# A hybrid state-space and local-attention block with its residual kept transposed and its projections in plain fp32

**Profiler page.** One profiled execution on the slowest core, in us unless ns is written; L12 is line 12 of the kernel. 1 busy time (PEld: TensorE's weight loads), 2 busy tenths in 40 slices (PEclk: granted clock), 3 DMA queues, 4 the chain that ended last, 5 costly groups with the idle time before them and its releaser, 6 DMA issues.

```text
span 248.1 us, 6206 instructions; the slowest of 8 cores (246.1 to 248.1 us)
## 1 busy us (share of the span) xinstructions
PE 220.7 (89%) x2082; PEld 172.1 (69%) x2082; DVE 183.0 (74%) x469; ACT 175.2 (71%) x538; POOL 147.4 (59%) x172
## 2 busy tenths in 40 slices
PE   0799889689999799999999999999999899979690
PEld 0367656267877578877788798878888598667370
DVE  6258989999998979599727767669858975834523
ACT  2076425358874899977999899969998599784120
POOL 0223565967877778899926685638735684541201
PEclk9999999999999999999999999999999999999977
DMA  5960121101010010000330000200010030100000
GB/s 144 275 205 1 37 93 42 42 3 36 11 24 0 1 44 1 3 4 16 88 91 3 0 4 0 46 3 21 4 42 4 21 87 3 40 6 3 21 0 21
DMA packets 7649, 9.25 MB, mean 37 GB/s; under 512 B 776, under 2 KB 5442, under 8 KB 7618
## 3 DMA queue, kind: packets, MB, share of 16 engines
q1 hardware_dynamic: 7460, 8.79, 13.5%
q10 hardware_dynamic: 158, 0.07, 0.1%
HBM read 4.66 MB, written 0.52 MB: 21 GB/s over the span
## 4 chain that ended last, share of the span: by engine, by line
PE 70%; DVE 17%; issue 4%; ACT 3%; POOL 2%; DMA 2%; POOLq 0%; DVEq 0%; ACTq 0%
PE shared L858 10%; PE shared L879 6%; PE shared L608 5%; PE shared L732 5%; PE shared L865 5%; PE shared L888 5%; PE shared L754 5%; PE shared L601 4%; PE shared L602 3%; PE shared L603 3%; PE shared L721 3%; PE shared L850 3%; PE shared L722 2%; PE shared L723 2%; DMA xin<-in_L_attn_x_dram 2%
## 5 line engine op out<-in xcount | busy, mean ns | idle before, releaser
L1071 ACT ACTIVATE probs<-shared,nmx 128x128 f32<-128x128 f32 x128 | 45.4, 374 | 6.6 <-DVE nmx L1334 6.1
L1415 POOL TENSOR_TENSOR rot<-rot,rs 128x512 f32<-128x512 f32 x32 | 41.0, 1283 | 10.0 <-DVE rs L1269 9.9
L1421 POOL TENSOR_TENSOR probs<-probs,rl 128x512 f32<-128x512 f32 x32 | 33.2, 1040 | 17.9 <-DVE rl L1341 17.9
L1439 POOL TENSOR_TENSOR rot<-rot,rnorm 128x512 f32<-128x512 f32 x32 | 33.2, 1043 | 9.0 <-ACT rnorm L995 8.2
L858 PE MATMUL shared<-kT,qT 64*64 64x128 f32 x512 | 34.9, 275 | 0.0
L858 PEld LDWEIGHTS shared<-kT,qT 64*64 64x64 f32 x512 | 27.2, 132 | 8.8 <-issue 8.8
L1334 DVE TENSOR_REDUCE nmx<-shared 128x4 f32<-128x512 f32 x32 | 21.9, 684 | 7.8 <-PE shared L858 5.0
L1071 ACT ACTIVATION_READ_ACCUMULATOR probs<-shared,nmx 128x1 f32 x128 | 27.2, 212 | 0.0
L608 PE MATMUL shared<-zeros_h 128*128 128x512 bf16 x69 | 20.4, 428 | 5.2 <-DVE rs L1269 1.6
L1268 DVE TENSOR_TENSOR rot<-shared,tab_c 128x512 f32<-128x512 f32 x32 | 21.8, 682 | 2.5 <-ACT sq L987 2.4
L601 PE MATMUL shared<-wqkv_hi,hT_hi 128*128 128x512 f32 x48 | 22.3, 465 | 0.6 <-DVE y L1326 0.4
(11 more groups left out here) (157 smaller groups left out, 564.0 us busy)
## 6 DMA issues: line engine op xcount, KB each, us to landing
v_even<-v_odd SPq DMA_DIRECT2D x28, 128.0 KB, 2.3
wqkv_s<-in_L_ffn_wqkv_dram SPq DMA_DIRECT2D x2, 768.0 KB, 7.5
w_s<-in_L_ffn_w_dram SPq DMA_DIRECT2D x2, 341.0 KB
xin<-in_L_attn_x_dram SPq DMA_DIRECT2D x2, 256.0 KB, 5.2
ropes<-const_dram SPq DMA_DIRECT2D x1, 512.0 KB, 7.9
wo_s<-in_L_ffn_wo_dram SPq DMA_DIRECT2D x2, 256.0 KB, 7.4
out_dram<-xnew SPq DMA_DIRECT2D x4, 128.0 KB, 1.9
cst<-const_dram SPq DMA_DIRECT2D x2, 192.0 KB, 4.2
```

What stands on the lines that cost most here:

```text
L1071: last = activation(probs[:, (n - 1) % 2, h, :], bank("scores", z, layer, arg)[:, h * P:(h + 1) * P], ACT.Exp, bias=nmx[:, (n - 1) % 2, h: ...
L1415: g.tensor_tensor(rot[:, slot, a, :], rot[:, slot, a, :], rs[:, slot, a, :], ALU.add).then_inc(s_rope_add, 1)
L1421: g.tensor_tensor(pair, pair, rl[:, (n - 1) % 2, :].unsqueeze(2).to_broadcast([P, 4, P]), ALU.mult).then_inc(s_p_norm, 1)
L1439: g.tensor_tensor(x, x, scale, ALU.mult).then_inc(s_qk_scale, 1)
```

**Timings so far.**

| | us |
|---|---|
| time, median of 3 runs (lowest, highest) | 249.88 (249.61, 250.54) |
| span of the profiled execution | 248.1 |
| TensorE busy | 220.7 (89%) |
| VectorE busy | 183.0 (74%) |
| ScalarE busy | 175.2 (71%) |
| GpSimd busy | 147.4 (59%) |
| q, k, v projections, three passes of 48 (L601, L602, L603) | 22.3 + 19.0 + 18.9 = 60.2 |
| up projections, three passes of 48 (L721, L722, L723) | 15.7 + 13.9 + 13.9 = 43.5 |
| masks and scores (L850, L858) | 12.2 + 34.9 = 47.1 |
| warm-up products (L608), 69 | 20.4 |
| residual transposes that go (L693 and half of L684) | 3.1 + 1.6 = 4.7 |
| busy from 60 to 220 us: TensorE, ScalarE | 154.7, 138.8 |

**Task.**

```python
def shift_token(t):                       # the upper 64 channels come from the token before
    t1, t2 = jnp.split(t, 2, axis=-1)
    return jnp.concatenate([t1, jnp.pad(t2, ((0,0),(1,0),(0,0)))[:, :-1]], axis=-1)

def layer(x, wqkv, qs, ksc, wo, lg, lb, w1, b1, w2, b2):
    q, k, v = jnp.split(shift_token(x) @ wqkv, 3, axis=-1)        # 8 heads of 64
    q, k = rotary_xpos(l2norm(q) * qs, l2norm(k) * ksc)
    x = x + local_attention(q, k, v) @ wo    # blocks of 64, each sees itself and the block before
    h = ln(shift_token(x)) * lg + lb
    a, g = jnp.split(h @ w1 + b1, 2, axis=-1)                     # 2 x 341
    return x + (a * gelu(g)) @ w2 + b2

x = x + ln(ssd_forward(ln(x), W_xproj, dt_bias, A_log, D))        # state 64, one head
x = x + ln(two_layers(ln(x)))
```

**Modification.** The residual now lives in `hM`, transposed and shifted (the upper 64 channels of a token stand one column after the lower ones, 513 columns in all), from the end of the state-space part on. The output and the down projection produce their result in that form, in two 64-row halves, and are added to it in place. The projections read `hM` and the fp32 weights directly, one product each; the high and low parts and the steps that made them go. `b2` is a further row of `w2`. The last down projection gets the residual added by products with the identity. The scores of one block are one step that takes turns among the four 64 x 64 quadrants, with the masks in quadrants as well. Rings of `sq`, `ss`, `hn`, `hnT` get a second buffer, `probs` and its companions a third. Rotary tables are made on GpSimd, the epsilon of the norms is added on VectorE. `ORDER` and `BANKS` are new throughout, and `WARM_UPS` has 14 products.

```diff
...
-            steps += [("scores", z, layer, (m, g)) for g in range(2)]
+            steps += [("scores", z, layer, m)]
...
-    s = [(n, z, layer, h) for n in ("x_turn", "x_lo", "x_hi", "resid_bias", "turn_h", "ln_stats", "ln_rstd", "ln_apply",
-                                    "turn_hn", "ln_affine", "hn_rest")]
+    s = [(n, z, layer, h) for n in ("turn_h", "ln_stats", "ln_rstd", "ln_apply", "turn_hn", "ln_affine")]
     s += [(n, z, layer, (h, j)) for j in range(CHUNKS) for n in ("up", "gelu", "gate")]
-    return s + [("down", z, layer, h), ("resid", z, layer, h)]
+    if layer == 0:
+        return s + [("down", z, layer, h), ("resid", z, layer, h)]
+    return s + [(n, z, layer, h) for n in ("last", "on_stats", "on_rstd", "on_apply", "store")]
...
-        if m in (0, 2):
-            s += [(n, z, layer, m // 2) for n in ("turn_x", "shift_lo", "shift_hi")]
+        if m in (0, 2) and layer == 0:
+            s += [(n, z, layer, m // 2) for n in ("turn_x", "x_lo", "x_hi")]
...
-    ("wx_turn", 0, 0, 0): 7, ("turn_xn", 0, 0, 1): 3, ("ssd_g", 0, 0, 0): 1, ("ssd_g", 0, 0, 1): 7,
-    ("turn_xn", 1, 0, 1): 1, ("ssd_y", 0, 0, 0): 1, ("ssd_off", 0, 0, 0): 3, ("ssd_y", 1, 0, 0): 8,
-    ("turn_x", 0, 0, 0): 1, ("ssd_off", 1, 0, 0): 3, ("turn_x", 0, 0, 1): 7, ("turn_k", 0, 0, 0): 6,
-    ("turn_h", 1, 1, 1): 2, ("turn_hn", 1, 1, 1): 11, ("up", 1, 1, (1, 0)): 5, ("down", 1, 1, 1): 3}
+    ("wx_turn", 0, 0, 0): 8, ("ssd_seg", 1, 0, 1): 4, ("turn_k", 0, 0, 0): 2}
...
-                _, w_hi, w_lo = weight_part(layer, "qkv"[a])
-                of = slice(m * P, (m + 1) * P)
-                mm(to, hT_hi[z][:, of], w_hi, start=True, stop=False)
-                mm(to, hT_hi[z][:, of], w_lo, start=False, stop=False)
-                return mm(to, hT_lo[z][:, of], w_hi, start=False, stop=True)
+                return mm(to, hM[z][:, m * P:(m + 1) * P], wqkv_s[:, layer, a * INNER:(a + 1) * INNER], start=True, stop=True)
...
                         for n_side, side in enumerate((1, 0)):
-                            part = to[:, n_side * HT:(n_side + 1) * HT]
-                            w_hi, w_lo = w1_hi[layer][:, side, of], w1_lo[layer][:, side, of]
-                            mm(part, w_hi, hnT_hi[:, :], start=True, stop=False)
-                            mm(part, w_hi, hnT_lo[:, :], start=False, stop=False)
-                            last = mm(part, w_lo, hnT_hi[:, :], start=False, stop=True)
+                            last = mm(to[:, n_side * HT:(n_side + 1) * HT], w1_s[:, layer, side, of], hnT[:, at % 2, :],
+                                      start=True, stop=True)
                         last.then_inc(s_up, 1)
                     elif name == "down":
...
+                        cols = HT + h
+                        pe.wait_ge(s_wmlp, N_WMLP)
+                        pe.wait_ge(s_setup, 1)
+                        pe.wait_ge(s_pads, 1)
+                        pe.wait_ge(s_gate, count.after("gate", z, layer, (h, CHUNKS - 1)))
+                        for j, size in enumerate(KS):
+                            for half in range(2):
+                                r, lo = half * (D // 2), HT * h + 1 - half
+                                last = mm(to[r:r + D // 2, 0:cols], w2_s[0:size, layer, j, r:r + D // 2],
+                                          uT[z][0:size, j, lo:lo + cols], start=j == 0, stop=j == CHUNKS - 1)
+                        last.then_inc(s_down, 1)
...
                         for k in range(HB):
-                            for j, size in enumerate(SIZES):
-                                last = mm(to[:, k * P:(k + 1) * P], uT[0:size, j, k * P:(k + 1) * P],
-                                          w2_s[0:size, layer, j, :], start=j == 0, stop=j == CHUNKS - 1)
-                        last.then_inc(s_down, 1)
+                            lo = (HB * h + k) * P
+                            for half in range(2):
+                                of = slice(half * (D // 2), (half + 1) * (D // 2))
+                                mm(to[:, k * P + of.start:k * P + of.stop], hM[z][:, lo + half:lo + half + P], ident[:, of],
+                                   start=k + half == 0, stop=False, skip_group_check=True)
+                            for j, size in enumerate(KS):
+                                last = mm(to[:, k * P:(k + 1) * P], uT[z][0:size, j, lo + 1:lo + 1 + P], w2_s[0:size, layer, j, :],
+                                          start=False, stop=j == CHUNKS - 1, skip_group_check=True)
+                        last.then_inc(s_last, 1)
                     elif name == "proj":
                         m, a = arg
-                        pe.wait_ge(s_shift_hi, count.after("shift_hi", z, layer, m // HB))
-                        pe.wait_ge(s_w_lo, count.after("w_lo", 0, layer, "qk"[a]))
...
+                        for b in range(2):
+                            mask = 3 if b else 1 + (m > 0)
+                            for g in range(2):
+                                r = DH * g
+                                mm(sides[g][WIN * b:WIN * (b + 1), :], ident_h[r:r + WIN, r:r + WIN],
+                                   masks_h[r:r + WIN, mask:mask + 1, :].to_broadcast([WIN, 4, P]), start=True, stop=False,
+                                   skip_group_check=True)
                         for h in range(4):
                             for b in range(2):
                                 lo = m * P + WIN * b
-                                keys = kT[z][r:r + DH, h, lo:lo + P]
-                                if b == 0:
-                                    keys = keys.rearrange("p (a b) -> p a b", a=2)[:, ::-1, :]
-                                last = mm(to[WIN * b:WIN * (b + 1), h * P:(h + 1) * P], qT[z][r:r + DH, h, lo:lo + WIN], keys,
-                                          start=False, stop=h == 3, skip_group_check=True)
+                                for g in range(2):
+                                    r = DH * g
+                                    keys = kT[z][r:r + DH, h, lo:lo + P]
+                                    if b == 0:
+                                        keys = keys.rearrange("p (a b) -> p a b", a=2)[:, ::-1, :]
+                                    last = mm(sides[g][WIN * b:WIN * (b + 1), h * P:(h + 1) * P], qT[z][r:r + DH, h, lo:lo + WIN],
+                                              keys, start=False, stop=h == 3, skip_group_check=True)
                         last.then_inc(s_scores, 1)
                     elif name == "turn_p":
                         pe.wait_ge(s_p_norm, count.nth("p_norm", n))
...
+                        cols = P + (m == BLK - 1)
                         for c in range(4):
-                            last = mm(to[:, 0:D], oT[:, c, :], wo_s[:, layer, c, :], start=c == 0, stop=c == 3)
+                            for half in range(2):
+                                r, lo = half * (D // 2), m * P + 1 - half
+                                last = mm(to[r:r + D // 2, 0:cols], wo_s[:, layer, c, r:r + D // 2], oT[z][:, c, lo:lo + cols],
+                                          start=c == 0, stop=c == 3)
...
-                        for dst in (hnT, hnT_hi):
-                            last = activation(dst[:, :], bank("turn_hn", z, layer, arg)[:, 0:HT], ACT.Identity, bias=lnb_s[:, layer:layer + 1],
-                                              scale=lng_s[:, layer:layer + 1])
-                        last.then_inc(s_ln_affine, 1)
+                        act.wait_ge(s_up, CHUNKS * count.nth("up", n - 2))
+                        activation(hnT[:, n % 2, :], bank("turn_hn", z, layer, arg)[:, 0:HT], ACT.Identity,
+                                   bias=lnb_s[:, layer:layer + 1], scale=lng_s[:, layer:layer + 1]).then_inc(s_ln_affine, 1)
...
-                    elif name == "shift_hi":
-                        h = arg
-                        dve.wait_ge(s_turn_x, count.nth("turn_x", n))
-                        lo, hi = HT * h + 1, min(T, HT * (h + 1) + 1)
-                        turned = bank("turn_x", z, layer, h)
-                        link(v.tensor_copy(hT_hi[z][D // 2:D, lo:hi], turned[D // 2:D, 0:hi - lo]))
-                        v.tensor_tensor(hT_lo[z][D // 2:D, lo:hi], turned[D // 2:D, 0:hi - lo], hT_hi[z][D // 2:D, lo:hi],
-                                        ALU.subtract)
-                        dve.wait_ge(s_shift_lo, count.nth("shift_lo", n))
-                        of = slice(HT * h, HT * (h + 1))
-                        v.tensor_tensor(hT_lo[z][0:D // 2, of], turned[0:D // 2, 0:HT], hT_hi[z][0:D // 2, of],
-                                        ALU.subtract).then_inc(s_shift_hi, 1)
-                    elif name == "hn_rest":
-                        dve.wait_ge(s_ln_affine, count.nth("ln_affine", n))
-                        v.tensor_tensor(hnT_lo[:, :], hnT[:, :], hnT_hi[:, :], ALU.subtract).then_inc(s_hn_rest, 1)
                     elif name == "x_hi":
```

(204 more changed lines are left out.)

209 lines of the change are left out of this document (79 added, 130 removed), and 94 rows, old and new, of tables (BANKS, ORDER).

**Estimate beforehand.** TensorE sets the pace before, with ScalarE close behind; after the cut the other engines become the limit. 249.9 us less 35 (8 before the middle stretch, 23 in it, 4 in the tail) is 215 us, range 203 to 229 us.

**Effect.** The kernel now needs 10.8% less time.

The kernel after takes 223.22 us (median; 222.58 to 223.91) against 250.21 us before (249.61 to 250.70): a ratio of 0.892, 95% interval 0.8895 to 0.8946. The span of the profiled execution falls from 248.1 to 221.1 us.

A forecast was written before the change was run, and what follows sets the result against it.

The forecast's parts named there:

- the two largest terms of TensorE's saving: TensorE: plain fp32 products in place of three passes save 18 us on up products and 14 us on projections.
- The main cause: Joint masks and scores on TensorE, 47.1 us before: may save 10 us if four quadrants overlap.
- Plain fp32 saves 14 us on the projections and 18 us on the up products: TensorE: projections from 1.25 to 0.95 us each, 14 us saved; up products, 43.5 us before, 18 us less.
- Useful TensorE work falls from 200 to 155 us: TensorE over the whole kernel: plain products, dropped residual transposes and joint scores cut useful work to about 155 us.
- The others become the limit: ScalarE sheds 15 of 175 us, VectorE 19 net of 183; ScalarE, 93% full, then sets the 60 to 220 us stretch.
- The stages: Before 60 us, VectorE sheds 8 us; 60 to 220 us takes 137 in place of 160, 23 less; tail 4 less.
- The way to the other side: Fewer warm-up products and more TensorE waits lower the clock; half clock for most gives about 265 us; chance 0.04 slower.

**Why the prediction was right, and where its steps failed.**

The forecast was 215 us in a range of 203 to 229 us, at 0.94 for faster; 223.2 us lies in the range, 8 us above the centre. The direction and the rough size held, several terms under them did not, and that they nearly cancel is luck: the two largest terms of TensorE's saving had the wrong sign, and the one that carries the change had less than half its size.

- **The main cause, which the forecast had at 10 us.** Masks and scores take turns among four 64 x 64 quadrants and so need 19.6 us of TensorE in place of 42.7 us, 23.1 us less. With this undone alone in the new kernel, in an order not fitted to it, the time is 246.62 us against 223.22 us, and the cores' median spans are 19 and 20 us longer: 19 to 23 us of the gain of 27 us. The forecast saw 68 ns a score record and took it as a sign that little was left; the joint step shows 31 ns a record (0.98 us for 32).
- **The condition, which the forecast left out.** It treated the order of steps as neutral. The new kernel in the old order takes 274.04 us, a part of which is half clock at its start; but from the first to the last score product two cores that had full clock there for all but 8 us took 172 us, against 133.9 us in the new order. The old kernel with joint scores and plain products takes 276.81 us (251.6 to 256.9 us on cores with a clock of 0.96 or more). With joint scores alone in the old kernel TensorE's busy time fell by 12 us and its idle time grew by 22 us. The shorter steps become time only in an order and a bank list that feed TensorE at the new pace; there it is busy 79.9 of 80 us from 100 to 180 us.
- **"Plain fp32 saves 14 us on the projections and 18 us on the up products": wrong in sign.** The old side was taken from added busy times, 60.2 and 43.5 us, which count overlapping records of interleaved passes several times. From start to start the three passes cost 38.3 and 20.2 us, and the plain products 43.9 and 22.1 us, 7.5 us more. Three passes put back for TensorE alone left the cores' median spans within 0.6 us, so the higher cost did little harm either. The estimate of 0.95 us for one plain projection was near, 0.91 us measured; it was the other side of the difference that was off.
- **"Useful TensorE work falls from 200 to 155 us": it fell from 202.3 to 196.5 us** (busy time without warm-up products; part of the rest ran at half clock). The score steps' gain is partly used up by the plain products, by 1.4 us of the output projection in halves, by 3.3 us of down products that now carry the residual, and by a longer half-clock start (the state-space products ahead of the attention part take about 6 us more, start to start).
- **"The others become the limit": half right.** ScalarE lost 18.1 us and VectorE 21.4 us (15 and 19 us forecast), and ScalarE is 94% busy from 100 to 140 us (93% forecast). But TensorE is still full there, so both bind: 24 us more of TensorE cost 19 to 23 us, and 6.7 us less of it gained 0.6 us.
- **The stages.** The first score product starts 4 us earlier (51.6 to 47.6 us), where 8 us were forecast. From the first to the last start of a score product the time shrinks from 165.5 to 133.9 us, 31.6 us less, where 23 us were forecast for the middle. From there to the end it grows from 31.0 to 39.6 us, where the forecast had the tail 4 us shorter: the new order leaves more of the last MLP for the end. 4.0 + 31.6 - 8.6 is the 27.0 us of the span.
- **The way to the other side, a falling clock, is real, and the new kernel pays a small part of it.** The forecast put it down to 55 fewer warm-up products and more waiting. TensorE ran at half clock until about 24 us in the new kernel and until 10 to 13 us in the old one; from there on the new kernel stayed at full clock until 218 us in the profiled execution. With three passes put back for TensorE alone, one core had 16 us more of half clock and was 5 to 6 us late; by that, the 11 to 14 us here are worth 4 to 5 us (an estimate), about what the start misses of its 8 us. No run gave the new kernel its old warm-up products back, so this stays open. With plain products alone in the old order the clock was 0.81 for over 120 us and the time 277.41 us.

**What to carry to other kernels.**

Price pipelined products from one start to the next in the timeline, never by adding the busy time of their groups: three interleaved passes looked like 60.2 us and were 38.3 us. Where a kernel walks a fixed order of steps over shared banks, shortening a step and keeping the order can lose more than it gains; refit the order and measure both together. Send small products that leave most of the array idle to different quadrants in turn, in one step: 32 records took 0.98 us here, where 16 in two quadrants took 1.02 us. And before two cores are compared by their mean clock, check in the timeline that the same records do run at a different pace.

**What the hardware showed unexpectedly.**

Tiles in four quadrants run at about twice the rate of the same tiles in two. One side's 16 records, two quadrants in turn, took 1.02 us, both sides' 32 in four quadrants 0.98 us. The Trainium skill, "TensorE: Matmul & The Clock Gate", section "Part 3: Packing small matmuls — row/col tiling", says that products in different tiles of the array run side by side. The traces agree.

Further clock levels appear beside half and full. The kernel before with plain products stood at 0.81 from 41 to 200 us on the slowest core, and cores with such a stretch were 22 to 25 us behind cores near full clock in the same execution. It came to all eight cores in one execution and spared a pair in another: cores 0 and 1 took 250.6 and 251.5 us while cores 2 and 3 beside them took 274.7 and 275.5 us. With joint scores and plain products in the old order, core 0 stood at 1.00 and core 2 of the same die at 0.81 from 100 to 140 us. The new kernel in the old order shows a level of 0.95 on five of eight cores (100 to 140 us of core 5). The Trainium skill, "TensorE: Matmul & The Clock Gate", section "Seeing it yourself", describes a peak-current limit that takes a whole die to 13/16 of 2.4 GHz once three of its cores run dense products. The level agrees with 0.81, the extent does not, and the measurement decides. Why the new order doesn't reach this level with the same plain products was not tried.

A clock of 1.00 in the profile can be a half clock. The new kernel on cores 0 and 5, by the windows of the profile:

```profile
10.00:20.00 10.00, 9.10 (x32) 7.01 (x32) 6.68 (x21) 5.42 (x19) 5.87 (x7) 1.00 0.93 289
```

```profile
10.00:20.00 10.00, 9.43 (x32) 7.05 (x33) 5.84 (x25) 5.42 (x19) 5.85 (x7) 0.50 0.92 260
```

By these rows core 0 had twice the clock of core 5. The timeline says otherwise: the same two records on core 0 and on core 5, and then in the kernel before, where the clock is 1.00 after an event at 13.0 us:

```profile
12.44 1.16 PE L758 MATMUL shared<-y,wx_bc 128*128 128x256 f32 x2
```

```profile
13.59 1.16 PE L758 MATMUL shared<-y,wx_bc 128*128 128x256 f32 x2
```

```profile
13.73 0.65 PE L799 MATMUL shared<-y,wx_bc 128*128 128x256 f32 x2
```

Both cores of the new kernel need 1.16 us where full clock needs 0.65 us, so both ran at half clock (1.2 in place of 2.4 GHz). The trace's first clock event of core 0 is at 24.0 us, and the profile counts the time before it as full. That is why cores with a mean clock of 0.995 and of 0.958 have the same spans here, 220.6 and 220.8 us: their clocks hardly differed. It doesn't show that half clock is free.
